# A graph layer on one core: weights loaded ahead of the clearing, and VectorE's step begun with the placing

### What is the reference?

```python
def _basis(pseudo):                       # (edges, 2) -> (edges, 9)
    p = jnp.clip(pseudo, 0.0, 1.0)
    grid = jnp.linspace(0.0, 1.0, 3)
    dist = jnp.abs(p[:, :, None] - grid[None, None, :])
    b = jnp.maximum(1.0 - dist * 2, 0.0)
    return jnp.einsum('ea,eb->eab', b[:, 0], b[:, 1]).reshape(p.shape[0], -1)

h = jnp.maximum(_layernorm(x), 0.0)
messages = jnp.einsum('ek,ei,kio->eo', _basis(edge_attr), h[src], weight)
out = jnp.zeros((100000, 32)).at[dst].add(messages)
degree = jnp.zeros((100000,)).at[dst].add(1.0)
out = out / jnp.maximum(degree, 1.0)[:, None]
return x + out + h @ root_w.T + root_b
```

### What does the change do?

The weights go on SyncE's queue behind the end-node indices, and ScalarE issues the clearing, now 11 rows of zeros in two pieces (6 and 5), behind its waits for those loads: the first piece ahead of the hats, the second behind them. GpSimd takes over the clearing of `zeros` and `w_bd` from VectorE. A square root of one column stands ahead of ScalarE's other work. The maps are written in pieces of 8, 40 and 50 groups, and SyncE enters the loop after the transposed tables, with no wait for the indices or the placed weights. In VectorE's step `place(s - 2)` moves from behind `scale_root` to the front, ahead of `spread_rows(s - 1)`.

```diff
--- before.py
+++ after.py
@@ -120,7 +120,7 @@
         bias_parts = sb("bias_parts", [3, CC], BF16)
         xg_early = sb("xg_early", [P, EARLY, GT * C])
 
-        MAP_PIECES = ((0, 32), (32, 96), (96, GRP))
+        MAP_PIECES = ((0, 8), (8, 48), (48, GRP))
         consts_made = sem("consts_made")
         pool_consts = sem("pool_consts")
         rows_padded = sem("rows_padded")
@@ -143,6 +143,7 @@
         bias_all_in = sem("bias_all_in")
         step_done = sem("step_done")
         zeros_made = sem("zeros_made")
+        w_bd_zero = sem("w_bd_zero")
         agg_zero = sem("agg_zero")
         agg_zero_in = sem("agg_zero_in")
         tables_up = sem("tables_up")
@@ -152,7 +153,7 @@
         root_turned = sem("root_turned")
         early_in = [sem(f"early_in{g}") for g in range(EARLY)]
 
-        CONSTS = 6 + 8 + 2 + 1
+        CONSTS = 5 + 8 + 2 + 1
         TABLE_STEPS = 7
 
         def gather(rows, idx, landed):
@@ -175,7 +176,7 @@
             pl_f = tmp("pl_f", [GRP, GT, P])
             maps_r = tmp("maps_r", [GRP, GT, MAPS, P])
 
-            ZERO_ROW, ZERO_ROWS = 1024, 10
+            ZERO_ROW, ZERO_ROWS = 1024, 11
             zeros = tmp("zeros", [P, ZERO_ROW])
             w_c = tmp("w_c", [P, K, C])
             iota_i = tmp("iota_i", [P, P], I32)
@@ -208,10 +209,11 @@
             is_wide = tmp("is_wide", [1, 1])
             is_early = tmp("is_early", [1, 1])
             again = tmp("again", [1, 1])
+            rooted = tmp("rooted", [P, 1])
             sweeps_f = tmp("sweeps_f", [1, 1])
             DMA_END = ZERO_ROW * ZERO_ROWS
-            ACT_CUTS = (DMA_END, DMA_END + 3000, DMA_END + 6800, DMA_END + 14200)
-            DVE_CUTS = (DMA_END + 14200, AGG_COLS)
+            ACT_CUTS = (DMA_END, DMA_END + 2600, DMA_END + 5800, DMA_END + 13200)
+            DVE_CUTS = (DMA_END + 13200, AGG_COLS)
             def turned(table):
                 return table[:].rearrange("g q (e t) -> g q t e", t=GT)
 
@@ -234,12 +236,11 @@
 
                 sp.wait_ge(rows_padded, 1)
                 load_rows(dst_r[:].rearrange("g q p -> g (q p)"), dst, dst_in)
+                for q in range(4):
+                    sp.dma_start(w_c[q * C:(q + 1) * C, :, :], weight.rearrange("k i o -> i k o")).then_inc(weights_in, 16)
                 sp.wait_ge(rows_padded, 3)
                 load_rows(src_r[:], src, idx_rows_in)
                 sp.dma_start(bias_r[:], root_b.rearrange("(a c) -> a c", a=1).broadcast_to([3, C])).then_inc(bias_in, 16)
-                sp.dma_start(bias[:], root_b.rearrange("(a c) -> a c", a=1).broadcast_to([P, C])).then_inc(bias_all_in, 16)
-                for q in range(4):
-                    sp.dma_start(w_c[q * C:(q + 1) * C, :, :], weight.rearrange("k i o -> i k o")).then_inc(weights_in, 16)
                 sp.wait_ge(consts_made, 3)
                 for b in range(4):
                     sp.dma_start(root_bd[b * C:(b + 1) * C, b * C:(b + 1) * C], root_w).then_inc(root_in, 16)
@@ -247,10 +248,10 @@
                 for n, (g0, g1) in enumerate(MAP_PIECES):
                     sp.dma_start(maps_dram[g0:g1, :, :, :].rearrange("g q m p -> g (q m p)"),
                                  maps_r[g0:g1, :, :, :].rearrange("g q m p -> g (q m p)")).then_inc(maps_out[n], 16)
+                sp.dma_start(bias[:], root_b.rearrange("(a c) -> a c", a=1).broadcast_to([P, C])).then_inc(bias_all_in, 16)
                 sp.wait_ge(sweeps_made, 1)
 
-                sp.wait_ge(idx_made, 1)
-                sp.wait_ge(weights_placed, 4)
+                sp.wait_ge(tables_up, 3)
 
             def make_hats(act):
                 act.dma_start(src_idx[:, 0:EARLY * GT].rearrange("p (g t) -> p g t", t=GT),
@@ -263,15 +264,23 @@
                               ).then_inc(attr_in, 16)
                 act.dma_start(attr_r[full_groups:GRP, 0:tail_edges * D],
                               edge_attr[full_groups * EG:E, :].rearrange("(g e) d -> g (e d)", g=1)).then_inc(attr_in, 16)
-                act.wait_ge(zeros_made, 1)
-                act.dma_start(agg[:, 0:DMA_END].rearrange("p (n z) -> p n z", n=ZERO_ROWS),
-                              zeros[:].unsqueeze(1).broadcast_to([P, ZERO_ROWS, ZERO_ROW])).then_inc(agg_zero_in, 16)
+                def clear_rows(n0, n1):
+                    act.dma_start(agg[:, n0 * ZERO_ROW:n1 * ZERO_ROW].rearrange("p (n z) -> p n z", n=n1 - n0),
+                                  zeros[:].unsqueeze(1).broadcast_to([P, n1 - n0, ZERO_ROW])).then_inc(agg_zero_in, 16)
+
                 act.wait_ge(consts_made, 1)
+
+                nc.scalar.activation(rooted[:], zero[:], ACT.Sqrt)
 
                 def clear(n):
                     cols = slice(ACT_CUTS[n], ACT_CUTS[n + 1])
                     nc.scalar.copy(agg[:, cols], zero[:].broadcast_to([P, cols.stop - cols.start])).then_inc(agg_zero, 1)
                 clear(0)
+
+                act.wait_ge(dst_in, 3 * 16)
+                act.wait_ge(weights_in, 4 * 16)
+                act.wait_ge(zeros_made, 1)
+                clear_rows(0, 6)
                 act.wait_ge(attr_clipped, 1)
                 one_attr = attr_c[:].rearrange("g (q e t d) -> g q t e d", q=GT, t=GT, d=D)
                 for d in range(D):
@@ -281,9 +290,10 @@
                                 maps_r[:, q, 2 * d + n, :].rearrange("g (t e) -> g t e", t=GT), one_attr[:, q, :, :, d],
                                 ACT.Relu, bias=-sign, scale=2 * sign)
                         last.then_inc(hats_made, 1)
+                clear_rows(6, ZERO_ROWS)
                 clear(1)
                 act.wait_ge(weights_done, 2)
-                act.wait_ge(consts_made, 6)
+                act.wait_ge(w_bd_zero, 1)
                 for q in range(4):
                     rows = slice(q * C, (q + 1) * C)
                     nc.scalar.copy(w_bd[rows, :, rows], w_c[rows, :, :]).then_inc(weights_placed, 1)
@@ -293,6 +303,8 @@
             def gather_early(pool):
                 nc.gpsimd.iota(iota_i[:], pattern=[[1, P]], base=0, channel_multiplier=0).then_inc(pool_consts, 1)
                 nc.gpsimd.iota(col_i[:], pattern=[[1, 1]], base=0, channel_multiplier=1).then_inc(pool_consts, 1)
+                nc.gpsimd.memset(zeros[:], 0.0).then_inc(zeros_made, 1)
+                nc.gpsimd.memset(w_bd[:], 0.0).then_inc(w_bd_zero, 1)
                 pool.wait_ge(idx_in, 16)
                 for g in range(EARLY):
                     for t in range(GT):
@@ -312,11 +324,9 @@
                 nc.vector.memset(dst_r[pad, :, :], PAD_NODE).then_inc(rows_padded, 1)
                 nc.vector.memset(attr_r[pad, :], 0).then_inc(rows_padded, 1)
                 nc.vector.memset(src_r[pad, :], 0).then_inc(rows_padded, 1)
-                nc.vector.memset(zeros[:], 0.0).then_inc(zeros_made, 1)
                 for cleared in (zero, quarter, root_bd, center):
                     nc.vector.memset(cleared[:], 0.0).then_inc(consts_made, 1)
                 nc.vector.memset(eps[:], EPS).then_inc(consts_made, 1)
-                nc.vector.memset(w_bd[:], 0.0).then_inc(consts_made, 1)
                 dve.wait_ge(consts_made, 4)
                 for b in range(4):
                     rows = slice(b * C, (b + 1) * C)
@@ -625,7 +635,7 @@
 
                                 for n in range(len(MAP_PIECES)):
                                     sp.wait_ge(maps_out[n], 16)
-                                sp.wait_ge(agg_zero_in, 16)
+                                sp.wait_ge(agg_zero_in, 2 * 16)
                             sp.dma_start(node_view(c), blocks_view(x, c)).then_inc(x_in[slot], 16)
                             if c == LAST:
                                 sp.dma_start(node_tail(), x[full_blocks * P:N, :]).then_inc(x_in[slot], 16)
@@ -719,7 +729,7 @@
                         def add_window(g, t, start):
                             win = win_of(g)
                             if g == 0 and t == 0:
-                                dve.wait_ge(agg_zero_in, 16)
+                                dve.wait_ge(agg_zero_in, 2 * 16)
                                 dve.wait_ge(agg_zero, 4)
 
                             dve.wait_ge(S["win_made"], g * GT + t // 2 * 2 + 2)
@@ -801,6 +811,8 @@
                             for n, (g0, g1, win) in enumerate(SECTIONS):
                                 if s == max(g0 - 1, 0):
                                     make_masks(n)
+                            if near:
+                                place(s - 2)
                             if mid:
                                 spread_rows(s - 1)
                             if s in summing:
@@ -813,8 +825,6 @@
                                 invert_degree(close[s])
                             if s in summing:
                                 scale_root(summing[s])
-                            if near:
-                                place(s - 2)
                             if s in close:
                                 if close[s] in POOL_CLOSES:
```

### What did one profiled run look like?

The page is one execution under the profiler, slowest core; times in us unless marked ns, Lnnn a source line. Parts: engine busy times, 40 slices in busy tenths (PEclk is TensorE's granted clock), DMA queues, the critical chain, the costliest instruction groups (busy, mean ns, idle before and its releaser), DMA issues. The chain is left out here.

```text
span 598.7 us, 14549 instructions
## 1 busy us (share of the span) xinstructions
PE 521.6 (87%) x4114; PEld 454.0 (76%) x4114; DVE 483.7 (81%) x1356; ACT 360.2 (60%) x1104; POOL 412.1 (69%) x429
## 2 busy tenths in 40 slices
PE   0229999999999999999999999998899989999870
PEld 0118998999899888988888887887777777887760
DVE  8355766687778878888888998988898989999974
ACT  6276676777666667666666666555555555555520
POOL 6777677777777777777777777777777666650042
PEclk9999999999999999999999999999999999999985
DMA  8979776689687978887789799788968677977343
GB/s 237 286 143 187 159 148 144 134 166 166 125 162 159 161 151 159 175 162 161 153 153 177 148 177 156 145 162 159 168 129 175 139 153 149 163 144 144 64 64 57
DMA packets 237157, 92.24 MB, mean 154 GB/s; under 512 B 216590, under 2 KB 222864, under 8 KB 236980
## 3 DMA queue, kind: packets, MB, share of 16 engines
q1 hardware_dynamic: 222338, 79.20, 66.8%
q0 software_dynamic: 12544, 6.45, 7.8%
q10 hardware_dynamic: 2196, 5.66, 3.2%
HBM read 71.60 MB, written 14.41 MB: 144 GB/s over the span
## 5 line engine op out<-in xcount | busy, mean ns | idle before, releaser
L159 POOL DMA_INDIRECT xg<-in_x_dram,src_idx x368 | 348.2, 946 | 122.8 <-issue 104.9
L965 PE MATMUL bank<-w_bd,spread 128*128 128x128 f32 x1764 | 219.8, 279 | 21.0 <-DVE placed L707 20.6
L965 PEld LDWEIGHTS bank<-w_bd,spread 128*128 128x128 f32 x1764 | 205.5, 192 | 30.5 <-DVE placed L707 30.1
L729 DVE TENSOR_TENSOR agg<-agg,bank 128x99 f32 (+4 forms) x392 | 114.2, 291 | 47.4 <-DVE agg L729 13.2
L695 DVE SCALAR_TENSOR_TENSOR spread<-bank,maps 128x1024 f32<-128x1024 f32 x98 | 119.5, 1219 | 18.6 <-ACT spread L866 10.8
L977 PE MATMUL bank<-placed,onehot 128*128 128x198 f32 (+4 forms) x784 | 124.6, 300 | 3.1 <-DVE agg L729 2.2
L889 ACT ACTIVATE onehot<-iota_row,minus_plane 128x128 f32<-128x128 f32 x392 | 126.4, 409 | 0.0
L977 PEld LDWEIGHTS bank<-placed,onehot 128*128 128x128 f32 x784 | 107.1, 192 | 6.3 <-DVE agg L729 3.2
L861 ACT ACTIVATE sq<-bank 128x128 f32<-128x128 f32 x98 | 27.2, 277 | 103.5 <-PE bank L947 103.5
L707 DVE TENSOR_TENSOR placed<-scaled,bank 128x384 f32<-128x384 f32 (+4 forms) x98 | 65.7, 671 | 1.0 <-PE bank L965 0.9
L894 ACT ACTIVATE onehot<-onehot 128x512 f32<-128x512 f32 x98 | 61.6, 629 | 0.0
(11 more groups left out here) (119 smaller groups left out, 565.9 us busy)
## 6 DMA issues: line engine op xcount, KB each, us to landing
maps<-basis_maps SPq DMA_DIRECT2D x392, 128.0 KB
node<-in_x_dram SPq DMA_DIRECT2D x48, 256.0 KB, 5.6
out_dram<-node SPq DMA_DIRECT2D x48, 256.0 KB, 3.5
xg<-in_x_dram,src_idx POOLq DMA_INDIRECT x368
agg<-zeros ACTq DMA_DIRECT2D x1, 5120.0 KB, 24.1
basis_maps<-maps_r SPq DMA_DIRECT2D x1, 1024.0 KB, 14.9
basis_maps<-maps_r SPq DMA_DIRECT2D x1, 512.0 KB, 14.1
attr_r<-in_edge_attr_dram ACTq DMA_DIRECT2D x1, 384.0 KB
```

The costliest lines, as they stand in the source:

```text
L159: return nc.gpsimd.indirect_dma_start(out=rows, out_offset=None, in_=x, in_offset=bass.IndirectOffsetOnAxis(idx, 0)).then_inc(landed, 16)
L729: nc.vector.tensor_tensor(a, a, ps_win[t][:, 0:win * CW], ALU.add).then_inc(S["win_added"], 1)
L965: last = nc.tensor.matmul(ps_msg[:, 0:GT * C], spread[g % 2][:, n, :], w_bd[:, k, :], start=(n == 0), stop=(n == K - 1))
```

### How long did it take before?

| what | value |
|---|---|
| time, median of 3 | 598.97 us |
| profiled execution | 600.35 us, its span 598.7 us |
| granted TensorE clock | 0.984 of full speed |
| busy: TensorE matmul, VectorE, ScalarE, GpSimd | 521.6, 483.7, 360.2, 412.1 us |
| clearing by DMA, 5120 KB, issue to landing | 24.1 us |
| first spread of VectorE | from 39.74 us on |
| spread, mean of 98 | 1219 ns |
| placing, mean of 98 | 671 ns |

### Did it help?

The kernel now needs 3.6% more time.

The changed kernel takes 620.47 us (619.03 to 621.22), against 598.93 us for the kernel before in the same comparison: a ratio of 1.0355, 95% interval 1.0336 to 1.0374. The span of the profiled execution is 619.5 us. The forecast was 592.0 us, with 586 to 599.5 as its range.

What follows compares the result with a forecast made beforehand. The start was held by VectorE's wait for weights, the loop by TensorE, always busy first and later 92.70 of 100 us. 598.97 - 7 for the start, 0 for the loop, gave 592.0 us, range 586 to 599.5.

Steps and rivals of the forecast that it cites:

- The wait for the weights goes: Start: VectorE's 9.87 us wait for weights, sharing DMA engines with 5 MB of zeros, goes once weights are ahead.
- About 4 us given back by ScalarE: Start: ScalarE makes the hats only once the weights are in, giving back about 4 us, an estimate.
- Seven microseconds off the first spread: Start: 9.87 - 4 + 1 takes 7 us off the first spread, before at 39.74 us; later zeros land before the first add.
- The smaller first piece brings time: Start: smaller first maps piece, SyncE's sooner requests and the table load gone ahead of the first square together bring about 1 us.
- The loop moves by nothing, within 5 us: Every loop step: placing ahead of root scaling changes the loop by 0 us, within 5 us.
- TensorE is full in the first part: Loop's first part: TensorE is busy all the time, so no order of VectorE brings anything.
- little time would leave the cycle elsewhere: Later loop: the next group's products still wait for placing, spread and transpose, so little time is saved.
- the other side: Steps without closing or root sum: VectorE stands 0.6 us in some 30 of 98, losing 18 us; 610 us; slower 0.11.
- The table load moved to the top: Start: one square root at the top loads a table for all, removing the 1.28 us load ahead of the first square.

### Why was the prediction wrong?

The time was 620.47 us against a forecast of 592.0 us. The change consists of two parts, and both lose: with only the new start the kernel took 607.49 us, with only the new order of VectorE's step 613.55 us, where before took 599.98 us beside them. 7.5 + 13.6 = 21.1 us, nearly the whole 21.5. The main cause is the order of the step, shown by those 13.6 us: VectorE, with the placing ahead of the spread, stands for TensorE's products, 36.8 us in 26 waits over the span (0.9 us before), 12.9 of them in 13 waits between 160 and 375 us. Not all of that is lost, as other waits get shorter. From its spread number 24 to number 66 (of 98, counted from 0) the kernel with only the new order took 230.8 us, before 219.4. Of these 11.4 us, 6.5 are time in which VectorE does nothing (38.5 against 32.0 us) and 4.9 are longer instructions, 3.9 of them in its small closings, which additions on GpSimd hold up (the last section shows it). Here are both stretches, first before and then with only the new order: the length, busy us of PE, PEld, DVE, ACT and POOL, clock, DMA and GB/s, then two groups of VectorE's instructions (busy us, mean ns | idle us before them), the root product (L751) and the closing (L779):

```profile
161.58:380.97 219.39, 213.75 (x1745) 187.23 (x1744) 187.38 (x529) 143.95 (x461) 169.83 (x177) 1.00 0.84 159
...
L751 DVE TENSOR_TENSOR node<-node,bank 128x512 f32<-128x512 f32 x21 | 14.3, 682 | 8.7 <-PE bank L1024 8.7
...
L779 DVE SCALAR_TENSOR_TENSOR node<-agg,bank,node 128x32 f32<-128x32 f32 x17 | 4.1, 244 | 0.0
```

```profile
163.25:394.02 230.77, 219.11 (x1751) 186.42 (x1751) 192.26 (x529) 142.65 (x461) 176.29 (x183) 1.00 0.80 153
...
L751 DVE TENSOR_TENSOR node<-node,bank 128x512 f32<-128x512 f32 x21 | 14.3, 683 | 4.1 <-PE bank L1024 4.1
...
L779 DVE SCALAR_TENSOR_TENSOR node<-agg,bank,node 128x32 f32<-128x32 f32 x17 | 8.0, 471 | 0.0
```

VectorE's busy time is 187.38 us of 219.39 in the first and 192.26 of 230.77 in the second; its wait for the root product fell from 8.7 to 4.1 us.

**The wait for the weights goes: right.** The 9.87 us are gone, and VectorE transposes its first rows at 26.06 us in place of 36.11.

**About 4 us given back by ScalarE, whose hats (its part of the basis tables) wait for the weights: wrong in size.** The hats start at 8.92 us, in time for everything behind them; before, they started at 8.84 us. ScalarE's queue gave nothing back.

**Seven microseconds off the first spread (9.87 - 4 + 1): wrong, and this is the step that failed in the start.** With only the new start the first spread came 5.1 us later, not 7 sooner. The forecast looked only at whether the late zeros would land before the first add to the sums (no add waited for them). It didn't ask what else needed the DMA engines meanwhile. The second piece of the clearing, issued at 10.38 us, took 35.1 us to land:

```profile
agg<-zeros ACTq DMA_DIRECT2D x1, 3072.0 KB, 13.7
agg<-zeros ACTq DMA_DIRECT2D x1, 2560.0 KB, 35.1
```

The maps go out to DRAM and come back through the same DMA engines, and VectorE's wait moved from the weights to the maps, 19.49 us long. With the old map pieces the new start took 603.22 us, and when the clearing was then issued at once, without waiting for indices and weights, it took 596.13 us, 3.7 us faster than before (599.82 beside it), with no wait for the weights either. So the late clearing costs 7.1 us, and the rest of the start brings a gain which the forecast was right to expect, though 3.7 us and not 7. The Trainium skill ("DMA: Bandwidth & Descriptors", section "Issuing engines are not separate DMA queues") says that DMAs issued by ScalarE, SyncE and GpSimd run on the same 16 engines and interleave; the 7.1 us agree.

**The smaller first piece brings time: wrong, it costs.** Going back to the old pieces saved 4.3 us in the new start, and the new pieces alone cost the kernel before 3.9 us (603.83 against 599.98; by the interval 1.4 to 4.1). Rows of 8, 40 and 50 groups load the DMA engines unevenly. Here the changed kernel's windows (busy us of PE, PEld, DVE, ACT, POOL, clock, DMA share, GB/s), while VectorE waits for its maps until 45.85 us:

```profile
36.00:40.00 4.00, 0.00 (x0) 0.00 (x0) 0.00 (x0) 0.00 (x0) 3.07 (x4) 1.00 0.89 216
...
42.00:46.00 4.00, 0.00 (x0) 0.00 (x0) 0.15 (x1) 0.00 (x0) 2.84 (x4) 1.00 0.21 53
```

In the last 4 us the DMA engines are 21% busy on average, and yet the maps are not there: a few engines have a backlog, which the mean hides. The trace's completion records say which transfers: for the second piece of zeros 6 engines report at 29.8 to 31.1 us and the other 10 at 39.6 to 45.5 us, the last two at 44.4 and 45.5; with the old pieces all 16 report between 35.1 and 40.0. The same records show 9, 11 and 11 completions from engines for the new map pieces, and 16, 16 and 3 for the old ones. The Trainium skill ("DMA: Bandwidth & Descriptors", section "Why a DMA increments its semaphore by 16 and not by 1") says that a DMA of this kind is split over the largest number of engines, at most 16, that divides its outer dimensions: 8, 10 and 10 engines for 8, 40 and 50 rows, 16 and 16 for 32 and 64. The trace agrees, with one completion more wherever fewer than 16 take part.

**The loop moves by nothing, within 5 us: wrong, and this is the larger miss.** Two reasons were given. That TensorE is full in the first part, so that no order matters there, was right once the pipeline is filled: between spreads 6 and 24 the kernel with only the new order loses nothing, though VectorE stands in that part too. That little time would leave the cycle elsewhere was right as far as gains go, but it was booked as zero, when the same consideration holds a loss. Between spreads 24 and 66 that kernel fell 11.4 us further behind. Another 3.1 us went between the first spread and number 6, where the first placing, now ahead of the second spread, waits 8.5 us (from 40.2 us on) for products that TensorE begins at 44.78 and ends at 48.66 us. The first spread of that profile came 1.2 us early; 11.4 + 3.1 - 1.2 is 13.3 us, about what the clock shows.

**The way in which the time ends on the other side was named, and is in the main what happened in the loop.** It said that behind a light step (one with neither a root sum nor a closing) VectorE would stand 0.6 us, 30 times where it is the limit too, 18 us in all, with 610 us as the outcome. Being slower was given a chance of 0.11. Measured: 26 waits in all, but 13 between 160 and 375 us, of 1.0 us each by the mean, and 13.6 us on the clock. That the product comes near is in part luck: half of the waits stand outside that stretch, most of them in the first part, where from spread 6 on they cost nothing; those inside are longer than 0.6 us; and other waits shrink beside them. The 610 us also counted the start as a gain. The mechanism isn't confined to one kind of step either. With the placing first only behind light steps the kernel took 607.28 us (7.5 of the 13.6 us, against 599.82), with it first only behind the others 601.55 us (1.8, against 599.71). The remaining 4.3 us, known to about 2 us, exist only with both together. One part is read in the traces: with the placing first everywhere, the centering stands between transpose and products behind a light step, and the stand there grows from 0.53 to 0.83 us in the stretch where both were read. That is 0.9 us of the 3.2 us by which the two kernels differ in that stretch (spreads 54 to 60); 1.7 us are a single closing that took 1.95 us. What makes up the whole of the 4.3 us stays open.

**The table load moved to the top: right, and worth nothing by itself.** It ends at 5.03 us instead of 38.54, and is the only one of the whole run where there were three, but the first spread waits for maps in any case.

### What carries over to other kernels?

Before moving an instruction ahead in an in-order engine, ask what it filled the wait with: here the spread (1.22 us) covered TensorE's products between the adds and the placing, and placing first laid the wait bare. Before booking a sum of waits as time lost, look at what the engine waited less for elsewhere: 12.9 us of new waits came with 6.5 us more standing. When a transfer is delayed to let a small one pass, follow its bytes to where they now fall, not only to their own first reader. If the weights are issued first, the clearing needn't be held back as well. And prefer row counts that are multiples of 16 for the pieces of a DMA: a first piece of 8 rows and others of 40 and 50 cost about 4 us against 32 and 64.

### What did the runs show that was not expected?

A mean DMA share can hide a queue: with 21% busy DMA engines a 128 KB transfer was still outstanding, and of the 16 engines that carried the zeros the last two reported only at 44.4 and 45.5 us.

VectorE's small closing of one block, 249 ns by its median, is held by GpSimd's addition of the bias when the two meet. It took 1.95 us in the run with only the new order of the step, across the start of such an addition:

```profile
349.40 1.95 DVE L779 SCALAR_TENSOR_TENSOR node<-agg,bank,node 128x32 f32<-128x32 f32 x1
```

```profile
350.00 1.28 POOL L586 TENSOR_TENSOR node<-node,bias 128x512 f32<-128x512 f32 x1
```

It ends just after the addition does (351.35 and 351.28 us), and the step that holds it took 8.15 us in place of 6.45. It isn't alone. In the nine traces 20 closings ran over an addition by more than 0.06 us; they took 0.40 to 1.95 us, and every one ended 0.05 to 0.07 us behind the addition. It is no wait of the program for that addition: before, the closing of the same block was through at 339.8 us, long ahead of this addition (348.45 us). The closing is the one instruction of the step whose two large operands, sums and nodes, both lie in SBUF. VectorE's spread, with one of its operands in PSUM, ran over an addition 120 times and took 1219 ns as ever. The 42 closings take 10.6 us before, where one met an addition, and 15.1 us with only the new order, where five did: 4.5 of its 13.6 us. In the changed kernel they take 14.4 us, with the placing first only behind light steps 13.7, with it first only behind the others 11.5. So a third of what the new order costs may be a matter of which closings fall on an addition, and not of the products; no run moved the addition to show it.
